# A graph network on one core: a quarter of the row gathers of the second repeat replaced by one-hot products on TensorE

### What is the reference?

```python
w = relu(edgefeats @ fnet_w1 + fnet_b1) @ fnet_w2 + fnet_b2
W = w.reshape(-1, 16, 16)
for _ in range(2):                      # the two repeats
    xj = hx[edge_src]                   # 412,500 rows of 16
    m = einsum('ei,eio->eo', xj, W)
    agg = segment_sum(m, edge_dst, n_nodes) / max(deg, 1)
    hx = gru_cell(agg, hx)
x = layernorm(x + hx)
msg = take(x, dst); tmp = take(msg, dst)
x = layernorm(x + segment_sum(tmp, src, n_nodes))
```

### What does the change do?

In the second repeat, in blocks 2 to 24, GpSimd gathers only six of the eight tiles of each octet. The rows of the other two tiles, of two octets at a time (a group, 512 edges; 184 groups), are picked on TensorE. The table `hx_tab` is loaded once into SBUF and split into three bf16 parts `xt`, so that their sum is the float32 value. A node number is cut into the lowest seven bits with the highest ones (`low_bits`, compared with partition and chunk of 1024 nodes) and three middle bits (`mid_bits`). For each of 13 chunks a 128x512 bf16 one-hot is made, nine by VectorE and four by ScalarE (two activations each), and multiplied by the three table parts: 39 matmuls of 512 columns in one PSUM bank. VectorE keeps the 16 partitions that the middle bits name, four small matmuls fold and transpose them, and ScalarE copies the rows into `xg`. The products are put behind `edge_sums`, seven chunks in even octets, six in odd ones. The numbers of the edges are loaded once per group to all partitions. Two loads of `hist` for layer 1 (`h_rows`) start later, since the table takes their space. Other lines merge semaphores and let the fallback of layer 1 use turns of three; the path run here does not take that fallback.

```diff
+TP = 2
+GE = 2 * TP * P
+XH, XG = 8, -(-NODES // (8 * P))
+HALF = XG // 2 + 1
+AH = 2
+DGS = ([0, 1, 2, 3, 4], [7, 8, 9, 10])
+DHOTS = (5, 9)
+DHOT = DHOTS[1]
+B0, B1 = 2, HB - 2
+BG = OPB // 2
+NGROUPS = (B1 - B0 + 1) * BG
+LOW = ~(7 * P) & 16383
+assert XH * P * XG >= NODES and XH * NC == P and GE <= 512
...
+        xt_f = arena[:, 14400:16064].rearrange("p (h f) -> p h f", f=NC)
+        xt = arena[:, 16064:18560].bitcast(BF16).rearrange("p (s g c) -> p s g c", s=PARTS, g=XG)
+        node_hot = arena[:, 18560:21888].bitcast(BF16).rearrange("p (g e) -> p g e", g=XG)[:, :, 0:GE]
+        src_all = arena[:, 21888:22912].bitcast(I32).rearrange("p (a e) -> p a e", a=2)[:, :, 0:GE]
+        low_bits = arena[:, 22912:23424].bitcast(I32)[:, 0:GE]
+        mid_bits = arena[:, 23424:24448].bitcast(I32).rearrange("p (a e) -> p a e", a=2)[:, :, 0:GE]
+        own_rows = arena[:, 24448:24960][:, 0:GE]
+        apart = arena[:, 24960:25472].bitcast(BF16).rearrange("p (a e) -> p a e", a=AH)[:, :, 0:GE]
+        away_no = sb("away_no", [P, XG])
+        node_no = sb("node_no", [P, XG])
+        part_i = sb("part_i", [P, 1], I32)
+        mid_i = sb("mid_i", [P, 1], I32)
+        mid_no = sb("mid_no", [P, 1])
+        fold = sb("fold", [P, NC])
...
+        def group_of(r, b, o, ahead):
+
+            if r == 0 or (isinstance(b, int) and not B0 <= b + (o + ahead) // OPB <= B1):
+                return None
+            return (b + (o + ahead) // OPB - B0) * BG + (o + ahead) % OPB // 2
...
+        def by_hand(r, b):
+
+            return OT - TP if r == 1 and not (isinstance(b, int) and not B0 <= b <= B1) else OT
...
+            def src_load(b, o, n):
+
+                first = ((b + (o + 10) // OPB) * OPB + (o + 10) % OPB) * OT + OT - TP
+                hold(sp, bits_cut, n + 1)
+                sp.dma_start(src_all[:, o // 2 % 2 ^ 1, :].rearrange("p (a e) -> p a e", a=2),
+                             src_spread(first)).then_inc(src_all_in[o // 2 % 2 ^ 1], 16)
+
+            def src_spread(first):
+
+                two = src[bass.ds(first * P, 2 * TE)].rearrange("(a e) -> a e", a=2)[:, 0:TP * P]
+                return two.unsqueeze(0).to_broadcast([P, 2, TP * P])
...
+                        n = group_of(r, b, o, 10)
+                        if n is not None and o % 2 == 0:
+                            src_load(b, o, n)
+                        if r == 1 and isinstance(b, int) and (b, o) == (HB - 2, 13):
                             hold(sp, hwin_stored, 16 * (HOCT + 2))
-                        if r == 1 and isinstance(b, int) and b == HB - 2 and o in (1, 9):
-                            h_rows(o // 8)
+                            hold(sp, rows_placed, NGROUPS + 2)
+                            h_rows(0)
+                        if r == 1 and isinstance(b, int) and (b, o) == (HB - 1, 0):
+                            h_rows(1)
...
+                        hold(sp, table, 16)
+                        hold(sp, xt_zero, 1)
+                        full = NODES // P
+                        sp.dma_start(xt_f[:, 0:full, :], hx_tab[0:full * P, :].rearrange("(h l) f -> l h f", l=P)
+                                     ).then_inc(xt_in, 16)
+                        sp.dma_start(xt_f[0:NODES - full * P, full, :], hx_tab[full * P:NODES, :]).then_inc(xt_in, 16)
...
-                    for k in range(OT):
+                    for k in range(by_hand(r, b)):
...
+                def row_sums(n, par, part):
+
+                    gs = range(HALF) if part == 0 else range(HALF, XG)
+                    if n is None:
+                        return
+                    hold(pe, node_hot_done, DHOT * n + DHOTS[part])
+                    hold(pe, act_hot_done, AH * 2 * n + AH * (part + 1))
+                    if part == 0:
+                        hold(pe, rows_placed, n + 1)
+                        if isinstance(n, int) and n == 0:
+                            hold(pe, xt_split, PARTS)
+                    for g in gs:
+                        for k in range(PARTS):
+                            mm = pe.matmul(bank[2 + par][:, 0:GE], xt[:, k, g, :], node_hot[:, g, :],
+                                           start=(g == 0 and k == 0), stop=(g == XG - 1 and k == PARTS - 1))
+                        mm.then_inc(node_hot_used, 1)
+
+                def row_folds(n, par):
+
+                    if n is None:
+                        return
+                    hold(pe, rows_masked, n + 3)
+                    for k in range(2 * TP):
+                        mm = pe.matmul(bank[2 + par][:, NC * k:NC * (k + 1)], own_rows[:, P * k:P * (k + 1)], fold[:, :],
+                                       start=True, stop=True)
+                    mm.then_inc(rows_folded, 1)
...
                         edge_sums(b, o, par)
+                        if o % 2 == 0:
+                            row_sums(group_of(r, b, o, 6), (o + 6) // 2 % 2, 0)
+                        else:
+                            row_folds(group_of(r, b, o, 3), (o + 3) // 2 % 2)
+                            row_sums(group_of(r, b, o, 5), (o + 5) // 2 % 2, 1)
...
+                def place_rows(b, o, n, par):
+
+                    if n is None:
+                        return
+                    t0 = b * OPB + o + 3
+                    hold(act, rows_folded, n + 2)
+                    hold(act, octet_summed, HOCT + t0 + 2)
+                    slot = (o + 3) % RING
+                    act.copy(xg[:, slot:slot + 2, OT - TP:, 0:NC],
+                             bank[2 + par][:, 0:2 * TP * NC].rearrange("p (a k f) -> p a k f", a=2, f=NC)
+                             ).then_inc(rows_placed, 1)
...
+                def act_hots(n, part):
+
+                    if n is None:
+                        return
+                    hold(act, bits_cut, n + 3)
+                    hold(act, node_hot_used, XG * n + (HALF if part == 0 else XG))
+                    if not (isinstance(n, int) and n == 0 and part == 0):
+                        hold(act, act_hot_done, 2 * AH * n + AH * part)
+                    for k in range(AH):
+                        g = (HALF if part == 0 else XG) - AH + k
+                        act.activation(apart[:, k, :], low_bits[:, :], ACT.Abs, bias=away_no[:, g:g + 1]
+                                       ).then_inc(hot_apart, 1)
+                    for k in range(AH):
+                        g = (HALF if part == 0 else XG) - AH + k
+                        hold(act, hot_apart, 2 * AH * n + AH * part + k + 1)
+                        act.activation(node_hot[:, g, :], apart[:, k, :], ACT.Relu, bias=1.0, scale=-1.0
+                                       ).then_inc(act_hot_done, 1)
...
+                        if o % 2 == 1:
+                            place_rows(b, o, group_of(r, b, o, 3), (o + 3) // 2 % 2)
+                        act_hots(group_of(r, b, o, 7 - (o + 1) % 2), (o + 1) % 2)
...
                 def spread_rows(b, o):
 
                     n = r * HOCT + b * OPB + o
-                    hold(dve, gathered[o % RING], 128 * (r * NSLOT[o % RING] + b * 2 + o // RING + 1))
+                    hold(dve, gathered[o % RING], rows_in(r, b, o))
+                    n_rows = group_of(r, b, o, 0)
+                    if n_rows is not None and o % 2 == 0:
+                        hold(dve, rows_placed, n_rows + 3)
...
+                def split_rows(k):
+
+                    part = xt[:, k, :, :].rearrange("p g c -> p (g c)")
+                    rest = xt_f.rearrange("p h f -> p (h f)")
+                    if k == 0:
+                        hold(dve, xt_in, 32)
+                    else:
+                        dve.wait_ge(xt_rest, k)
+                    dve.tensor_copy(part, rest).then_inc(xt_split, 1)
+                    if k < PARTS - 1:
+                        dve.wait_ge(xt_split, k + 1)
+                        dve.tensor_tensor(rest, rest, part, ALU.subtract).then_inc(xt_rest, 1)
+
+                def cut_bits(n, par, pair):
+
+                    hold(dve, src_all_in[par], 16 * (pair + 1))
+                    hold(dve, node_hot_used, XG * n + HALF)
+                    hold(dve, rows_masked, n + 1)
+                    if not (isinstance(n, int) and n == 0):
+                        hold(dve, node_hot_done, DHOT * n)
+                    if not (isinstance(n, int) and n == 0):
+                        hold(dve, hot_apart, AH * 2 * n)
+                    dve.tensor_scalar(low_bits[:, :], src_all[:, par, :], LOW, None, ALU.bitwise_and)
+                    dve.tensor_scalar(mid_bits[:, par, :], src_all[:, par, :], 7, 7, ALU.logical_shift_right,
+                                      ALU.bitwise_and).then_inc(bits_cut, 1)
+                    dve.wait_ge(bits_cut, n + 3)
+
+                def node_hots(n, part):
+
+                    gs = DGS[part]
+                    if part == 1:
+                        hold(dve, node_hot_used, XG * n + XG)
+                    for g in gs:
```

(119 more changed lines are left out.)

### What did one profiled run look like?

How to read it: one execution, slowest core, us unless ns; L and a number is a source line. 1 busy time by engine, 2 the same in 40 slices (tenths; PEclk the granted TensorE clock), 3 DMA queues, 4 the chain that set the end, 5 groups by cost and what they waited for, 6 DMA issues and landing times.

```text
span 8537.3 us, 136242 instructions
## 1 busy us (share of the span) xinstructions
PE 4107.0 (48%) x37599; PEld 3051.9 (36%) x37599; DVE 2777.5 (33%) x8070; ACT 2365.3 (28%) x5909; POOL 6191.7 (73%) x6511
## 2 busy tenths in 40 slices
PE   2666676666666666666542332332332323322335
PEld 1444444444444444444432222222222222222225
DVE  2444444444444544444341111111111111111112
ACT  0454555555555555555340000000000000000001
POOL 5777777777777777777377777777777777777770
PEclk9556666666665665666665555555555555555555
DMA  4222222222222222222111111111111111111121
GB/s 54 34 38 37 38 36 37 38 36 38 38 38 36 37 37 38 37 39 35 37 34 21 23 22 22 22 22 22 22 22 22 22 21 22 23 22 22 21 43 37
DMA packets 1039521, 266.39 MB, mean 31 GB/s; under 512 B 817898, under 2 KB 1037154, under 8 KB 1037663
## 3 DMA queue, kind: packets, MB, share of 16 engines
q1 hardware_dynamic: 831413, 203.26, 12.6%
q0 software_dynamic: 207296, 53.35, 7.2%
HBM read 150.74 MB, written 105.78 MB: 30 GB/s over the span
## 4 chain that ended last, share of the span: by engine, by line
POOL 58%; issue 21%; PE 11%; DVE 5%; DMA 2%; SPq 1%; DVEq 1%; ACT 0%; POOLq 0%; ACTq 0%
POOL xg L798 58%; PE bank L907 5%; PE bank L971 2%; DVE arena L1523 2%; PE bank L956 2%; DVE hot_phi L1464 1%; PE bank L1082 1%; DVE fresh L1479 1%; PE bank L952 1%; PE bank L985 1%; DMA xg<-in_x,src_c 0%; DMA arena<-agg 0%; DMA hist<-zeros 0%; PE bank L1059 0%; PE bank L936 0%
## 5 line engine op out<-in xcount | busy, mean ns | idle before, releaser
L798 POOL DMA_INDIRECT xg<-hx_tab,src_c x3224 | 3063.7, 950 | 1055.1 <-issue 980.9
L798 POOL DMA_INDIRECT xg<-in_x,src_c x3224 | 3088.0, 958 | 1000.8 <-issue 994.4
L952 PE MATMUL bank<-slot_hot,xg 128*32 128x8 f32 x12896 | 322.9, 204 | 4175.5 <-DVE arena L1523 4174.9
L1523 DVE TENSOR_TENSOR arena<-bank,xg 128x1024 f32<-128x1024 f32 x806 | 983.3, 1220 | 3310.0 <-DMA xg<-hx_tab,src_c 3136.9
L952 PEld LDWEIGHTS bank<-slot_hot,xg 128*32 128x32 f32 x12896 | 268.8, 148 | 4558.0 <-issue 4557.5
L1132 ACT ACTIVATE arena<-steps_no,bias_c 128x401 bf16<-128x401 f32 x3224 | 1716.2, 621 | 15.7 <-DMA hx_tab<-arena 15.7
L1161 ACT COPY x_sb<-bank 128x16 f32<-128x16 f32 x806 | 137.2, 170 | 4176.1 <-PE bank L956 4170.0
L907 PE MATMUL bank<-arena,hot_phi 128*125 128x401 bf16 x3224 | 1239.0, 538 | 11.0 <-ACT arena L1132 7.9
L956 PE MATMUL bank<-arena,h_sb 128*32 128x128 f32 x12896 | 874.3, 415 | 0.0
L907 PEld LDWEIGHTS bank<-arena,hot_phi 128*125 128x125 bf16 x3224 | 651.3, 213 | 529.7 <-issue 325.9
L1478 DVE TENSOR_TENSOR h_most<-h_most,hwin 125x400 bf16<-125x400 bf16 x403 | 148.6, 369 | 1846.6 <-PE bank L907 1841.5
(11 more groups left out here) (181 smaller groups left out, 2258.6 us busy)
## 6 DMA issues: line engine op xcount, KB each, us to landing
xg<-in_x,src_c POOLq DMA_INDIRECT x3224
h_tab<-h_sb SPq DMA_DIRECT2D x403, 128.0 KB
xg<-hx_tab,src_c POOLq DMA_INDIRECT x3224
h_sb<-h_tab SPq DMA_DIRECT2D x403, 128.0 KB, 2.0
hist<-hwin SPq DMA_DIRECT2D x403, 97.7 KB
ef_sb<-in_edge_attr SPq DMA_DIRECT2D x100, 208.0 KB
arena<-hist SPq DMA_DIRECT2D x4, 2539.1 KB
agg<-win SPq DMA_DIRECT2D x102, 49.5 KB
```

Of the source, the lines that this page charges most:

```text
L798: pool.indirect_dma_start(out=xg[:, o % RING, k, 0:NC], out_offset=None, in_=rows_of, in_offset=bass.IndirectOffsetOnAxis(ap=src_c[:, par, ...
L952: pe.matmul(bank[o % 2][XW * j:XW * (j + 1), col:col + NS], xg[:, o % RING, k, :], slot_hot[:, par, OT * o + k, :], start=True, stop=True, ...
L1523: dve.tensor_tensor(xo[:, o % 2, :, :].rearrange("p k (n i) -> p k n i", n=NS), hots_at(o).unsqueeze(3).to_broadcast([P, OT, NS, NC]), xg[ ...
```

### How fast was the old version?

| | |
|---|---|
| median of 3 runs | 8542.4 us (8540.89 to 8544.12) |
| the profiled execution's own time | 8539.02 us |
| its span in the profile | 8537.3 us |
| mean granted TensorE clock | 0.57 of full speed |
| PE / PEld busy | 4107.0 / 3051.9 us |
| DVE / ACT / POOL busy | 2777.5 / 2365.3 / 6191.7 us |
| chain that ended last, by engine | POOL 58%, issue 21%, PE 11%, DVE 5%, DMA 2% |

### What was predicted before the run?

GpSimd's gather issuing was taken to bound the second repeat: 20.1 us a pair falling to 15.7 (15.0 bound plus hand-over stalls), times 184 pairs, 810 us saved, 7740 us. Range 7615 to 8080 us.

### What happened to the run time?

Change in run time: -9.3%.

| | before | after |
|---|---|---|
| median | 8541.65 us (4 runs) | 7751.06 us (7747.38 to 7754.8, 4 runs) |
| ratio after / before | | 0.9075 (95% interval 0.9059 to 0.909) |
| span of the profiled execution | 8537.3 us | 7745.6 us |
| mean granted TensorE clock | 0.57 | 0.726 |

The account below looks back on a forecast made before the run.

Parts of the forecast that it names:

- GpSimd bounds the kernel, and twelve gathers take 15.0 us: Second repeat: gathers at 1.25 us each set the pace; twelve need 15.0 us a pair, saving up to about 920 us.
- the lower end of the forecast, 7615 us: Whole kernel: lower end of the range 7615 to 8080 us, set by GpSimd's bound.
- The 39 products that pick the rows of a pair fit beside the gathers only if TensorE's clock rises, and it will most of the time: TensorE, second repeat: some 25 us a pair at 1.2 GHz, 14 us at 2.4 GHz; higher level expected most of the time.
- 0.46 us that was estimated: TensorE: one 512-column product at 1.2 GHz, from eight of 401 columns in 2.89 us; 18 us for all 39.
- TensorE's sum, 9 us of products and 5 us of the rest for a pair: TensorE at 2.4 GHz: half of the products' 18 us, plus two thirds of old work with folds, 14 us a pair.
- VectorE about 10 us, ScalarE's passes at most 0.75 us each: Per pair: VectorE rises from 3.2 to about 10 us, ScalarE gets eight passes of at most 0.75 us; both fit.
- What lies between 15.0 and 15.7 us a pair: stalls in the hand-overs between VectorE, ScalarE and TensorE: Second repeat: one buffer of hots costs some stalls, so 15.7 us a pair was taken above GpSimd's 15.0.
- 17.5 us a pair: Second repeat: pace of a pair of octets at the slow end of the range, given as 8080 us.
- The strongest way to slower: TensorE's clock stays at 1.2 GHz: 25 us a pair, 900 us lost, about 9440 us; slower was given 0.10.
- That a busy TensorE alone does not bring the higher clock: Kernel before: granted clock 0.50 under 48-column matmuls at full busy share, so the windows' small matmuls may lose the higher level.

### Why was the prediction right, and where its reasons missed?

Main cause of the outcome: GpSimd's issuing of gathers sets the pace of the second repeat, and the change takes four of sixteen gathers (one per tile of 128 edges) from each pair of octets, that is, of every sixteen tiles; there are 184 such pairs. A pair went from 20.06 to 15.74 us. With the gathers removed and nothing put in their place the kernel took 7617.9 us, 927 us less than the kernel before in the same rounds; with the one-hot work added as well it takes 7751 us. So 133 us of the relief are given back, because the passes of VectorE that make the one-hots lengthen the gathers beside them.

- **GpSimd bounds the kernel, and twelve gathers take 15.0 us.** Right. Without the added work a pair took 12 x 2300 / 1841 = 15.0 us, and the lower end of the forecast, 7615 us, which is this bound alone, is 3 us from that kernel's time.
- **The 39 products that pick the rows of a pair fit beside the gathers only if TensorE's clock rises, and it will most of the time.** Right. The stretch 5000 to 7300 us shows a granted clock of 0.89, against 0.50 over the same stretch with the products and all their work left out. With 13 products in place of 39 it was 0.65, with 52 it was 0.92: the dense products bring it. Eighteen products took 4.04 us at a clock of 1.00, 0.22 us each, about the half of 0.46 us that was estimated; 21 of them, begun at 0.50 behind the 64-column matmuls that reduce a window of 64 tiles, took 6.15 us. The Trainium skill, page "TensorE: Matmul & The Clock Gate", section "Wait — 56ns, not 53.3ns?", gives 426.7 ns for a 512-column matmul on the cold clock and 215.7 ns on the warm one; the trace agrees, with about 0.43 us at 0.50 and 0.22 us at 1.00.
- **TensorE's sum, 9 us of products and 5 us of the rest for a pair.** Slightly small: the products are busy for 1401.8 us of 2300, 9.6 us a pair, the rest 5.2, together 14.8 us of 15.74. That is a second limit close behind: 13 more products per group took the kernel to 8123 us, with 329.8 us of GpSimd waiting for TensorE.
- **VectorE about 10 us, ScalarE's passes at most 0.75 us each.** Right as bounds: VectorE is busy 1255.6 us of 2300, 8.6 us a pair, since a pass took 0.49 us or less where 0.58 was scaled, and ScalarE's passes take 0.72 and 0.62 us.
- **What lies between 15.0 and 15.7 us a pair: stalls in the hand-overs between VectorE, ScalarE and TensorE.** Right in size, wrong in cause; this is the step that missed. No row stood behind the 0.7 us, so that the size came out is luck. (The prediction's sum is also rounded: 8542 - 810 is 7732, where 7740 was forecast, and 17.5 us a pair is 8064, where the range ended at 8080.) In the changed kernel GpSimd waits 3.4 us of 2300 for TensorE. Instead each gather is longer, 1008 ns against 950 before and 945 without the added work; 12 x 0.063 us x 184 = 139 us, which covers the 133. From 5000 to 5600 us the gathers that overlap one of VectorE's passes for the one-hots (a one-tensor operation from SBUF to SBUF) last 1.131 us, the others 0.955. With the same one-hots made by a two-tensor operation with one operand in PSUM the mean gather fell to 962 ns, though VectorE was busier, 68% against 55%, and the gathers beside these passes and no others last 0.944 us, as long as those beside none. The work slowed the bound engine from outside its own queue, which a sum of busy times per engine does not show. That TensorE need not be full for it is shown by the one-hot work put beside all sixteen gathers: 8641.5 us, 96 us slower than the kernel before, with TensorE idle for about 4 us of each pair of 20.6 us and GpSimd waiting 1.8 us of 2300 for it.

The Trainium skill, page "SBUF — State Buffer", section "Who interferes with whom", says that VectorE's `tensor_scalar` from SBUF to SBUF can take a pair of SBUF ports that it shares with GpSimd, and that an instruction with at most one SBUF input outside such modes does not contend. The measured gathers agree with it, 1.131 us beside the one form, 0.944 beside the other. No run here shows the ports themselves, and not every one-tensor pass from SBUF to SBUF was seen to lengthen a gather: 45 gathers that overlap only the first int32-to-int32 pass of a group last 0.943 us. All 45 began before the pass did, so they do not decide whether that form is harmless.

Hand-overs and TensorE were not nothing: they hide behind the longer gathers. With the one-hots made by the two-tensor form alone the kernel took 7743 us, with two thirds of the products left out alone 7736 us, with both 7641 us. Either edit alone leaves the other limit standing: 15.6 us a pair in the first case, 15.7 in the second.

The strongest way to slower, TensorE staying at 1.2 GHz and 9440 us, did not come; what the kernel takes with TensorE at that level all through was not run.

Left open: how much of the limit at 15.6 us is TensorE's own work and how much its waits for VectorE, with which it shares one buffer of one-hots (in the changed kernel 132.8 us of TensorE's idle time in 2300 end with VectorE's multiplication of gathered rows); only the two together were relieved.

### What carries over to other kernels?

When work moves off the engine that sets the pace, price what the new work does to that engine's remaining instructions: compare the mean duration of its instruction before and after, and split it by what overlaps. Add TensorE work as long bf16 matmuls and read the granted clock of the stretch, since here two thirds fewer products took the clock from 0.89 to 0.65. When one repair gives almost nothing, look at whether the bound engine now waits for someone else before dropping it; try the pair of repairs.

### What did the runs show of the hardware that was not expected?

- The form of VectorE's operation changed the length of GpSimd's indirect DMA issue: 1008 ns on average with the one-hots made by one-tensor SBUF-to-SBUF passes, 962 ns with two-tensor ones with an operand in PSUM, 945 ns with none made. The price of the second form is on VectorE, 743 ns for 512 columns against 491.
- That a busy TensorE alone does not bring the higher clock, which the prediction had read from the kernel before, showed again within ten microseconds. A full busy share went with both clocks: 0.50 from 6010 to 6011 us under 64-column float32 matmuls, 1.00 from 6017 to 6018 us under 512-column bf16 ones.
- In a stretch where TensorE was 94% busy, 13 more matmuls of 512 columns per pair cost 2.17 us, 0.17 us each, under the 0.22 us that one takes at the higher clock.
